# Expert-weight loads and residual stores moved from ScalarE's DMA queue to SyncE's, in an adaLN block with retention and a mixture of experts

## The chip, the cores and the metric

The kernel runs on one core of one Trainium2 chip. The metric is the device time of one launch in microseconds (us). The core has five instruction streams that run side by side and meet at semaphores: TensorE (PE), VectorE (DVE), ScalarE (ACT), GpSimd (POOL) and SyncE (SP), which does nothing but wait and issue DMAs. ACT, SP and POOL each issue DMAs into a queue of their own (q10, q1 and q0 in the profile); 16 DMA engines serve them all.

## What is computed

The input x has 4 batches of 512 tokens of 256 features. An adaLN modulation (shift, scale and gate, two sets) is made from a small conditioning matrix c. Then, with the reference's names cut down:

```python
mod = (silu(c) @ wmod).reshape(4, 6, 1, 256)
h = layernorm(x) * (1 + ca) + sa
q, k, v = h @ wq + bq, h @ wk + bk, h @ wv + bv         # 16 heads of 16
scores = einsum('bhnd,bhmd->bhnm', q, k) * dmask         # decay gamma**(n-m), causal
ret = scores @ v;  norm = group_norm(ret, per head) * gn_w + gn_b
x = x + ga * ((silu(h @ wg + bg) * norm) @ wo + bo)
h = layernorm(x) * (1 + cb) + sb
top2 of 8 experts by h @ gate_kernel, softmax weights
x = x + gb * sum over the two experts of  w * ((silu(h @ w0[e]) * (h @ w1[e])) @ wo[e])
```

An expert holds w0 and w1 (256 x 512 each) and wo (512 x 256), 512 KB each, 1.5 MB together; all eight are 12 MB of float32 and stay in SBUF in the tile `we`.

## The kernel before

**Stages.** Four passes, b = 0 to 3, make the attention of batch b and, beside it, the second half of batch p = b - 1: values and group norm of p, the output projection (`out_rows`, L1505), the residual update of `xs`, the second layer norm (`second_normed`, L715), its transposes (`turn_h2`), and, one pass later again, the router's choice. POOL then scatters the token rows of batch p - 1, sorted by expert, to a buffer in DRAM: 8 indirect DMAs of 128 rows a batch (`scatter`, L570). A row is 521 floats: the features, 8 weights, the token's number and the gate gb. After the passes come 39 tiles of 128 sorted rows. For each, SP loads the rows (`load_rows`, L434), PE multiplies by the expert's weights, and POOL adds the result to the output in DRAM with an indirect DMA (L612). The first 9 tiles (`EARLY`) are made while the last batches are still routed; PE waits once, ahead of the first tile, until all expert weights are there (`pe.wait_ge(we_in, 16 * 3 * E)` behind `b = B - 1`, after `values(B - 1, 1)` and `turn_rows(0, 0)`).

**Order.** All of it is written out by hand: each engine has one list of steps, and semaphores hold them together. PE's and DVE's or ACT's use of PSUM banks goes by two rings, `front` and `tail`; `front.full` counts filled banks, so a wait on `front.filled(b, "g1")` is a wait until PE has made the second half of the gate projection of pass b. In one pass PE goes: q0, router and the first half of `values` for the batch before, q1, k0, second half of `values` (this sets `pv_done`), k1, group-norm averages, v and k rows, g0, states, g1, `out_rows`, scores, `from_states` (L1465), `turn_x` for the next batch, `turn_h2`. In pass 3, g1 comes after `values(3, 1)`.

**What DMA each queue issues.** SP: the inputs, the four modulation rows out to DRAM (`gsc_dram`, `gb_dram`, after `modrow_ready`) and back as broadcasts (`load_ga`, `load_sbcb`, `fill_gb`), then `load_rows` and eight pad tiles. ACT: the small vectors; `load_expert(0)` and `(1)` at the end of the keys of pass 0; `load_expert(2b)` behind `queries(b, 0)` and `load_expert(2b + 1)` behind `keys(b, 0)` in pass b; `store_x(p)`, the 512 KB of the residual of batch p, to the output, behind `features(b + 1)`; `store_x(3)` between tiles 2 and 3. The residual has to be in the output before POOL adds to it: POOL waits for `x2_out` ahead of its first addition and for `x2_last` ahead of its tenth.

**Who uses what SP brings.** `load_ga(b)` feeds POOL's `scale_wo(b)` (L548) and `add_bias(b)`, whose end is `x1_ready`; `load_sbcb(b)` feeds POOL's `modulate(b)` (L537, L540), whose end is `h2_ready`; `fill_gb(b)` feeds ACT's `gb_copies(b)` (L720). `fill_gb(b)` waits until the scatters of batch b - 1 have landed, and so does ACT's `second_normed(b)`, since both write `h2`, which the scatters read.

**Aliases.** Expert 7's place in `we` holds `wmod` and expert 6's the modulation rows at the start, which is why `load_expert(6)` waits for `gb_out`.

Of the kernel before, what the change touches and what calls it, by code (L numbers as in the profile page):

```python
# [29 lines left out]
P = 128  # L30
B, S, D = 4, 512, 256
# [3 lines left out]
NC = S // P  # L35
# [17 lines left out]
SETS = 2  # L53
# [72 lines left out]
def adaln_block(nc, x, wq, bq, wk, bk, wv, bv, wg, bg, wo, bo, gn_w, gn_b, gamma,  # L126
                gate_k, w0, w1, wo_e, c, wmod, out):
    ctx = ExitStack()
    with ctx:
# [17 lines left out]
        xs = sb("xs", [P, B * NC, D])  # L147
        wq_s, wk_s, wv_s, wg_s, wo_s = (sb(n, [P, FT, D]) for n in ("wq_s", "wk_s", "wv_s", "wg_s", "wo_s"))
        gate_s = sb("gate_s", [P, FT, E])
        we = sb("we", [P, E, WE])  # L150
# [113 lines left out]
        front = Ring(front_items(), ps[2:6], sem("front_full"), {"act": sem("front_act"), "dve": sem("front_dve")})  # L264
        tail = Ring(tail_items(), ps[6:8], sem("tail_full"), {"act": sem("tail_act"), "dve": sem("tail_dve")})


        def sems(names):
            return [sem(n) for n in names.split()]

        c_in, wmod_in, wmod_late, vec_in, gam_in, bv_in, bo_in, w_in, wg_in, wo_in, we_in, gb_rows, gb_copied = sems(
            "c_in wmod_in wmod_late vec_in gam_in bv_in bo_in w_in wg_in wo_in we_in gb_rows gb_copied")
# [7 lines left out]
        gb_out, gsc_out, tmpl_out, tmpl_zero = sems("gb_out gsc_out tmpl_out tmpl_zero")  # L280
        wob_ready, bog_ready, x1_ready = sems("wob_ready bog_ready x1_ready")
# [3 lines left out]
        pv_done, st_masked, state_ready = sems("pv_done st_masked state_ready")  # L285
        gn_stat, gn_full, gn_dev, gn_ab, ro_ready, prod_ready = sems(
            "gn_stat gn_full gn_dev gn_ab ro_ready prod_ready")
        x2_out, x2_last, shift2, h2n_ready, h2m_ready, h2_ready, row_ready = sems(
            "x2_out x2_last shift2 h2n_ready h2m_ready h2_ready row_ready")
# [49 lines left out]
        out_v = out[0:NTOK, :].rearrange("(b t p) d -> b p t d", p=P, t=NC)  # L339
        wk_v = lambda w: w.rearrange("(k p) n -> p k n", p=P)  # L340
        wmod_v = wk_v(wmod)
        we_v = [(0, w0, FT, F), (FT * F, w1, FT, F), (2 * FT * F, wo_e, KF, D)]
# [16 lines left out]
        def wait(eng, pair):  # L359
            if pair is not None:  # L360
                eng.wait_ge(pair[0], pair[1])
# [14 lines left out]
        @block.sync  # L376
        def _(sp):
            def load_x(b):
                sp.dma_start(xs[:, b * NC:(b + 1) * NC, :], x_v[b]).then_inc(x_in[b], 16)

            sp.dma_start(c_s, c).then_inc(c_in, 16)
            load_x(0)
            sp.dma_start(wmod_s[:, :, 0:2 * D], wmod_v[:, :, 0:2 * D]).then_inc(wmod_in, 16)
            for s, d in ((wq_s, wq), (wk_s, wk), (wv_s, wv)):
                sp.dma_start(s[:, :, :], wk_v(d)).then_inc(w_in, 16)
            sp.dma_start(wmod_s[:, :, 2 * D:6 * D], wmod_v[:, :, 2 * D:6 * D]).then_inc(wmod_late, 16)
            sp.dma_start(wg_s[:, :, :], wk_v(wg)).then_inc(wg_in, 16)
            for b in range(1, B):
                load_x(b)
            sp.dma_start(wo_s[:, :, :], wk_v(wo)).then_inc(wo_in, 16)  # L390
            sp.dma_start(gate_s[:, :, :], wk_v(gate_k)).then_inc(wo_in, 16)

            sp.wait_ge(modrow_ready, 1)
            for m in range(3):
                sp.dma_start(gsc_dram[:, m * D:(m + 1) * D], modrow[32 * m:32 * m + B, :]).then_inc(gsc_out, 16)
            sp.dma_start(gb_dram, modrow[96:96 + B, :]).then_inc(gb_out, 16)
            sp.wait_ge(gsc_out, 16 * 3)

            def load_ga(b):
                sp.dma_start(ga_bc[:, b % 2, :], gsc_dram[b, 0:D].partition_broadcast(P)).then_inc(ga_in[b % 2], 16)  # L400

            def load_sbcb(b):
                sp.dma_start(sbcb[:, :], gsc_dram[b, D:3 * D].partition_broadcast(P)).then_inc(sbcb_in, 16)

            load_ga(0)
            load_sbcb(0)
            load_ga(1)

            def fill_gb(b):

                if b:
                    sp.wait_ge(scattered, SCATTERS * b)
                sp.dma_start(h2[:, 0, GB:ROW], gb_dram[b].partition_broadcast(P)).then_inc(gb_rows, 16)


            for b in range(1, B):
                p = b - 1
                sp.wait_ge(pv_done, SETS * b)
                if b + 1 < B:
                    sp.wait_ge(x1_ready, b)  # L420
                    load_ga(b + 1)
                if p >= 1:
                    sp.wait_ge(h2_ready, p)
                    load_sbcb(p)
                if p == 0:
                    sp.wait_ge(gb_out, 16)
                fill_gb(p)

            def load_rows(i, s):

                r = sp.value_load(table(i)[0:1, 0, bass.ds(i, 1)], min_val=0, max_val=PAD_ROW)
                if not (isinstance(i, int) and i < 2):
                    sp.wait_ge(row_used, i - 1)
                sp.dma_start(rows[s % 2], routed[bass.ds(r, P), :]).then_inc(row_in[s % 2], 16)  # L434

            sp.wait_ge(tab_ready, 2)
            sp.wait_ge(scattered, SCATTERS * (B - 2))
            for i in range(EARLY):
                load_rows(i, i)
                if i == 1:  # L440
                    sp.wait_ge(h2_ready, B - 1)
                    load_sbcb(B - 1)
                if i == 4:
                    fill_gb(B - 1)
                if i == 7:

                    sp.wait_ge(tmpl_ready, 1)
                    sp.dma_start(routed[PAD_ROW:PAD_ROW + P, :], tmpl).then_inc(tmpl_out, 16)
                    sp.wait_ge(pad_ready, 1)
                    for e in range(E):  # L450
                        r = sp.value_load(padi[0:1, e:e + 1], min_val=0, max_val=PAD_ROW - P)
                        sp.dma_start(routed[bass.ds(r, P), :], tmpl).then_inc(pad_out, 16)
            sp.wait_ge(tab_ready, 4)
            sp.wait_ge(tmpl_out, 16)
            sp.wait_ge(pad_out, 16 * E)
            sp.wait_ge(scattered, SCATTERS * B)
            loads = (N_TILES - EARLY) // 4
            with sp.Fori(0, loads) as j:
                for s in range(EARLY, EARLY + 4):
                    load_rows(4 * j + s, s)  # L460
            for i in range(EARLY + 4 * loads, N_TILES):
                load_rows(i, i)
            sp.wait_ge(x2_last, 16)
            sp.wait_ge(x2_out, 16 * (B - 1))
            sp.wait_ge(gb_out, 16)
            sp.wait_ge(added, 16 * N_TILES)
# [175 lines left out]
        def _(act):  # L642
# [76 lines left out]
                act.wait_ge(gb_rows, 16 * (b + 1))  # L719
                a.copy(h2[:, 1:NC, GB:ROW], h2[:, 0:1, GB:ROW].broadcast_to([P, NC - 1, D])).then_inc(gb_copied, 1)  # L720

            def load_expert(e):
                for o, w, k, n in we_v:
                    act.dma_start(we[:, e, o:o + k * n].rearrange("p (k n) -> p k n", k=k),
                                  w[e].rearrange("(k p) n -> p k n", p=P)).then_inc(we_in, 16)

            def store_x(b):
                wait(act, tail.drains(b, "wo23"))
                act.dma_start(out_v[b], xs[:, b * NC:(b + 1) * NC, :]).then_inc(x2_last if b == B - 1 else x2_out, 16)

            def top_tanh(b):
                act.wait_ge(vd_ready, b + 1)
                a.activation(vt[:, :], vd[:, :], ACT.Tanh, scale=0.5).then_inc(vt_ready, 1)
# [7 lines left out]
            for b in range(B):  # L741
                p, final = b - 1, b == B - 1
                queries(b, 0)
                if b == B - 1:
                    act.wait_ge(gb_out, 16)
                if b:
                    load_expert(2 * b)
                if p >= 1:
                    top_tanh(p - 1)
                queries(b, 1)  # L750
                if b == 0:
                    a.mul(bgh_s[:, :], bg_s, 0.5).then_inc(bgh_ready, 1)
                    act.wait_ge(bgh_ready, 1)
                keys(b, 0)
                if b:
                    load_expert(2 * b + 1)
                keys(b, 1)
                if b == 0:
                    load_expert(0)
                    load_expert(1)  # L760
                if p >= 1:
                    gb_copies(p - 1)
                if p >= 0:
                    group_normed(p)
                    act.wait_ge(prod_ready, FT * p + FT)
                gate(b, 0)
                if not final:
                    normed(b + 1)
                    gate(b, 1)
                if p >= 0:  # L770
                    second_normed(p)
                if not final:
                    features(b + 1)
                if p >= 0:
                    store_x(p)
                if p >= 0:
                    if p == 0:
                        act.wait_ge(mod2_ready, 2)
                    h2_features(p)
            b = B - 1  # L780
# [40 lines left out]
            act_step(1, 1)  # L821
            second_normed(b)
            act_step(2, 2)
            store_x(b)
            h2_features(b, [0])
            act_step(3, 3, between=lambda: h2_features(b, [1]))
            top_tanh(b)
# [943 lines left out]
```

## Time and profile before

| | before |
|---|---|
| device time, median of 3 runs | 408.87 us (407.44 to 409.67) |
| the profiled execution's own time | 409.67 us |
| its span, first to last instruction | 408.0 us |
| mean granted TensorE clock | 0.972 |
| PE busy | 364.8 us (89%) |
| DVE busy | 255.9 us (63%) |
| POOL busy | 229.1 us (56%) |
| ACT busy | 171.2 us (42%) |
| DMA | 49.05 MB, mean 120 GB/s |

The busy time of an engine leaves out the instructions that only issue a DMA; on the timeline they stand under ACTq, SPq or POOLq with their own duration. A timeline row gives start, duration, engine, line and operation; "x3" is a merged run of three, and the bracket at its end is how long the engine had been idle before it and what ended that ("issue": nothing that the profile shows). The chain of waits is followed back from the last instruction, so what stands on it is what the end waited for. The granted clock is in shares of full speed; 0.50 is the lower level of 1.2 GHz.

### The profile page before, as it was taken

To read this page: it belongs to the slowest core of one execution; us is meant where nothing else is said; L and a number is where in the kernel's file an instruction comes from. 1 tells how busy PE (TensorE), PEld (TensorE's weight loads), DVE (VectorE), ACT (ScalarE), POOL (GpSimd) and SP (SyncE) were. 2 spreads that over 40 slices of the span, in tenths; PEclk is the share of its full clock that TensorE was granted. 3 is DMA by queue.
4 is the path that set the end of the run, shared out by engine and by line. 5 is a ranking of instruction groups with operands and counts; after the bars stand their busy time and mean duration, and the time that the engine had idled before them with its cause. 6 is when DMAs were issued, how large, how long until landed. Compare 5 with 4: busy or idle time off the path is not lost.

```text
span 408.0 us, 11447 instructions
## 1 busy us (share of the span) xinstructions
PE 364.8 (89%) x3889; PEld 271.6 (67%) x3890; DVE 255.9 (63%) x726; ACT 171.2 (42%) x262; POOL 229.1 (56%) x172
## 2 busy tenths in 40 slices
PE   3897899899998798894998899999999999999980
PEld 3464657676765576553664588888888888888860
DVE  6458527756954885751474577777777777777740
ACT  3334246444453313312321355555555555555520
POOL 3112520654781737073556377777777777777751
PEclk9999899999999989896999999999999999999997
DMA  6855090165456442155279434343333333333222
GB/s 231 286 178 187 3 322 17 47 213 211 153 174 226 158 133 64 60 183 157 41 196 322 94 69 80 78 78 78 78 78 78 77 75 66 67 74 73 50 26 26
DMA packets 32322, 49.05 MB, mean 120 GB/s; under 512 B 3198, under 2 KB 18972, under 8 KB 32284
## 3 DMA queue, kind: packets, MB, share of 16 engines
q1 hardware_dynamic: 12968, 19.92, 17.2%
q0 software_dynamic: 8176, 13.65, 14.9%
q10 hardware_dynamic: 11140, 14.96, 10.8%
q8 instruction: 26, 0.43, 0.5%
q14 instruction: 12, 0.10, 0.1%
HBM read 30.35 MB, written 18.16 MB: 119 GB/s over the span
## 4 chain that ended last, share of the span: by engine, by line
PE 67%; DVE 8%; issue 7%; ACT 5%; DMA 5%; POOL 3%; SPq 2%; POOLq 0%; ACTq 0%; DVEq 0%
PE ps L1686 15%; PE ps L1391 9%; PE ps L1667 6%; PE ps L1666 6%; PE ps L1670 6%; PE ps L1678 3%; PE ps L1505 3%; PE ps L1657 3%; PE ps L1410 3%; PE ps L1480 2%; DMA out_dram<-wg_s,qd 2%; PE ps L1573 2%; PE ps L1444 2%; POOL routed L570 2%; DVE sm L1017 2%
## 5 line engine op out<-in xcount | busy, mean ns | idle before, releaser
L602 POOL TENSOR_TENSOR w_lo<-we,w_hi 128x1024 fp32r<-128x1024 f32 x30 | 74.2, 2472 | 25.4 <-ACT w_hi L806 25.4
L1686 PE MATMUL ps<-we,qeo 128*128 x312 | 77.4, 392 | 6.5 <-ACT qeo L791 6.2
L1686 PEld LDWEIGHTS ps<-we,qeo 128*128 128x128 f32 x312 | 58.3, 193 | 24.8 <-issue 17.2
L791 ACT COPY qeo<-ps 128x512 f32<-128x512 f32 x39 | 22.8, 586 | 105.0 <-PE ps L1678 105.0
L612 POOL DMA_INDIRECT out_dram<-wg_s,qd x30 | 47.0, 1568 | 34.6 <-issue 13.3
L570 POOL DMA_INDIRECT routed<-h,idx x32 | 32.8, 1025 | 20.1 <-DVE idx L1131 11.2
L1292 DVE TENSOR_TENSOR w_halves<-we,w_halves 128x1024 fp32r<-128x1024 f32 x30 | 36.8, 1225 | 7.9 <-ACT w_halves L806 7.9
L1657 PE MATMUL ps<-we,xn 128*128 x72 | 36.2, 627 | 0.1
L1272 DVE SCALAR_TENSOR_TENSOR sm<-sm,ps 128x512 f32<-128x512 f32 x39 | 26.5, 680 | 12.9 <-ACT sm L796 12.9
L1264 DVE CAST rT_halves<-ps 128x256 fp32r<-128x256 f32 x30 | 12.7, 424 | 34.0 <-PE ps L1573 34.0
L806 ACT CAST w_hi<-we 128x1024 fp32r x30 | 31.6, 1053 | 0.0
L806 ACT CAST w_halves<-we 128x1024 fp32r x30 | 31.4, 1048 | 0.0
L1666 PE MATMUL ps<-w_halves,rT_halves 128*128 128x512 f32 x60 | 29.2, 487 | 0.0
L1279 DVE TENSOR_TENSOR sm<-sm,ps 128x512 f32<-128x512 f32 x39 | 26.6, 681 | 0.7 <-PE ps L1657 0.4
L1666 PE MATMUL ps<-w_hi,rT_halves 128*128 128x512 f32 x60 | 26.1, 436 | 0.0
L1678 PE MATMUL ps<-ident,sm 128*128 128x128 f32 x156 | 23.5, 273 | 0.3 <-DVE sm L1279 0.3
L1667 PE MATMUL ps<-w_hi,rT_halves 128*128 128x512 f32 x60 | 23.6, 394 | 0.0
L1667 PE MATMUL ps<-w_halves,rT_halves 128*128 128x512 f32 x60 | 23.6, 394 | 0.0
L1678 PEld LDWEIGHTS ps<-ident,sm 128*128 128x128 f32 x156 | 19.1, 140 | 6.7 <-issue 2.1
L796 ACT ACTIVATE sm<-ps 128x512 f32<-128x512 f32 x39 | 23.6, 604 | 0.0
L715 ACT ACTIVATE h<-xs,nmr,rs 128x256 f32<-128x256 f32 x16 | 8.3, 590 | 32.1 <-POOL nmr L514 17.4
L1017 DVE TENSOR_TENSOR sm<-ps,dmask 128x512 f32<-128x512 f32 x32 | 19.8, 682 | 1.7 <-PE ps L1444 1.6
(228 smaller groups left out, 709.0 us busy)
## 6 DMA issues: line engine op xcount, KB each, us to landing
rowbuf<-routed SPq DMA_DIRECT2D x39, 260.5 KB, 2.9
we<-in_ffn_w_kernel_dram ACTq DMA_DIRECT2D x16, 512.0 KB, 4.2
we<-in_ffn_wo_kernel_dram ACTq DMA_DIRECT2D x8, 512.0 KB, 6.6
routed<-z SPq DMA_DIRECT2D x9, 260.5 KB, 4.2
xs<-in_attn_x_dram SPq DMA_DIRECT2D x4, 512.0 KB, 11.9
out_dram<-xs ACTq DMA_DIRECT2D x4, 512.0 KB, 3.4
we<-in_wmod_dram SPq DMA_DIRECT2D x1, 1024.0 KB, 10.0
sbcb<-gsc_dram SPq DMA_DIRECT2D x4, 256.0 KB, 4.4
```

Of the source, the lines that this page charges most:

```text
L570: g.indirect_dma_start(routed, bass.IndirectOffsetOnAxis(ap=idx[:, k, t:t + 1], axis=0), h2[:, t, :], None).then_inc(scattered, 16)
L602: g.tensor_tensor(w_lo[1], expert_up(e, 1), w_hi[1].bitcast(F32), ALU.subtract)\
L612: g.indirect_dma_start(out, bass.IndirectOffsetOnAxis(ap=meta[s % 4][:, TOK - D:TOK - D + 1].bitcast(I32), axis=0), ey[s % 2], None, compu ...
L806: a.copy(w_hi[which], expert_up(e, which)).then_inc(w_hi_ready[which], 1)
L1017: v.tensor_tensor(sm[:, u, j, :, :, :, :].rearrange("p t f q n -> p t (f q n)"), front.bank(b, n)[:, :].rearrange("p (t m) -> p t m", t=2) ...
L1292: v.tensor_tensor(w_lo[0], expert_up(e, 0), w_hi[0].bitcast(F32), ALU.subtract)\
L1391: last = mm(front.bank(b, n)[:, :], s[:, k, ft * P:(ft + 1) * P], hT[:, k, :], start=k == 0, stop=k == FT - 1)
L1657: last = mm(up_ps[s % 2][which][:, :], rT[s % 2][:, k, :], weights(e, (which * FT + k) * F, F), start=k == 0, stop=k == FT - 1)
L1666: mm(dst, rT_hi[s % 2][:, k, :], w_hi[which][:, k * F:(k + 1) * F], start=k == 0, stop=False)
L1667: mm(dst, rT_lo[s % 2][:, k, :], w_hi[which][:, k * F:(k + 1) * F], start=False, stop=False)
L1678: last = tr(ps[5][:, k * P:(k + 1) * P], ein[s % 2][:, k * P:(k + 1) * P], ident[:, :])
L1686: last = mm(down_ps, eit[s % 2][:, k, :], weights(e, 2 * FT * F + k * D, D), start=k == 0, stop=k == KF - 1)
```

## The change

The functions `load_expert` and `store_x` move from ACT's list to SP's, with `sp.dma_start` in place of `act.dma_start`; all 24 expert loads and all 4 residual stores leave ACT. The bytes, the destinations and the semaphores they increment are the same. Their places in SP's list:

- Experts 0 and 1 behind `load_ga(1)`, which is behind the round trip of the modulation rows; the wait on `front.filled(0, "q0")` stands ahead of them.
- In pass b = 1 to 3, experts 2b and 2b + 1 together behind the wait on `pv_done` (the end of `values(b - 1, 1)`).
- Then a new wait, on `front.filled(b, "g1")` (in pass 3 `"g0"`), and behind it the rest of the pass: `store_x(b - 2)` where there is one, `load_ga(b + 1)`, `load_sbcb(b - 1)` and `fill_gb(b - 1)`.
- `store_x(2)` behind `load_rows(1)`, `store_x(3)` behind `load_rows(3)`.

```diff
+            def load_expert(e):
+                for o, w, k, n in we_v:
+                    sp.dma_start(we[:, e, o:o + k * n].rearrange("p (k n) -> p k n", k=k),
+                                 w[e].rearrange("(k p) n -> p k n", p=P)).then_inc(we_in, 16)
...
+            def store_x(b, done_sem):
+                wait(sp, tail.drains(b, "wo23"))
+                sp.dma_start(out_v[b], xs[:, b * NC:(b + 1) * NC, :]).then_inc(done_sem, 16)
...
-            for b in range(1, B):
+            for b in range(B):
                 p = b - 1
-                sp.wait_ge(pv_done, SETS * b)
-                if b + 1 < B:
-                    sp.wait_ge(x1_ready, b)
-                    load_ga(b + 1)
-                if p >= 1:
-                    sp.wait_ge(h2_ready, p)
-                    load_sbcb(p)
-                if p == 0:
+                if b == 0:
+                    sp.wait_ge(front.full, front.filled(b, "q0"))
+                else:
+                    sp.wait_ge(pv_done, SETS * b)
+                if b == B - 1:
                     sp.wait_ge(gb_out, 16)
-                fill_gb(p)
+                load_expert(2 * b)
+                load_expert(2 * b + 1)
+                if p >= 0:
+                    sp.wait_ge(front.full, front.filled(b, "g0" if b == B - 1 else "g1"))
+                    if p >= 1:
+                        store_x(p - 1, x2_out)
+                    if b + 1 < B:
+                        sp.wait_ge(x1_ready, b)
+                        load_ga(b + 1)
+                    if p >= 1:
+                        sp.wait_ge(h2_ready, p)
+                        load_sbcb(p)
+                    fill_gb(p)
...
             for i in range(EARLY):
                 load_rows(i, i)
                 if i == 1:
+                    store_x(B - 2, x2_out)
                     sp.wait_ge(h2_ready, B - 1)
                     load_sbcb(B - 1)
+                if i == 3:
+                    store_x(B - 1, x2_last)
...
-                if b == B - 1:
-                    act.wait_ge(gb_out, 16)
-                if b:
-                    load_expert(2 * b)
...
-                if b:
-                    load_expert(2 * b + 1)
                 keys(b, 1)
-                if b == 0:
-                    load_expert(0)
-                    load_expert(1)
...
-                if p >= 0:
-                    store_x(p)
...
             act_step(2, 2)
-            store_x(b)
             h2_features(b, [0])
```

## Rows read from the trace of the kernel before

**Rows 1.** The page, part 4: shares of the chain that ended last.
```profile
PE 67%; DVE 8%; issue 7%; ACT 5%; DMA 5%; POOL 3%; SPq 2%; POOLq 0%; ACTq 0%; DVEq 0%
```
**Rows 2.** Timeline of ACT: start, duration, what; passes 0 and 2.
```profile
17.90 1.44 ACT L675 ACTIVATE qeo<-ps,bqp,par 128x512 f32<-128x512 f32 x2
...
82.30 0.90 ACTq L724 DMA_DIRECT2D we<-in_ffn_w_kernel_dram  x2
82.88 0.77 ACT L675 ACTIVATE qeo<-ps,bqp,par 128x512 f32<-128x512 f32 x1
...
83.54 0.78 ACT L675 ACTIVATE qeo<-ps,bqp,par 128x512 f32<-128x512 f32 x1
...
110.92 2.07 ACT L715 ACTIVATE h<-xs,nmr,rs 128x256 f32<-128x256 f32 x4 [5.33 <-DMA routed<-h,idx]
```
**Rows 3.** The chain of waits, pieces in order of time, around one residual store.
```profile
113.76 0.78 ACT hT L665
114.54 0.14 ACTq L729
114.69 0.53 ACT hT L665
```
**Rows 4.** Timeline of SP: start, duration, what.
```profile
34.34 22.91 SPq L400 DMA_DIRECT2D ga_bc<-gsc_dram  x2
...
91.44 0.43 SPq L403 DMA_DIRECT2D sbcb<-gsc_dram  x1
110.86 0.32 SPq L413 DMA_DIRECT2D h<-gb_dram  x1
```
**Rows 5.** Timeline of PE: starts and ends of the steps in question, and its stalls.
```profile
41.94 1.05 PE L1465 MATMUL ps<-qd,parts 32*32 32x64 f32 x50 [1.63 <-issue]
...
89.28 1.76 PE L1480 MATMUL ps<-sm,vx 64*32 64x64 f32 x128
...
101.40 1.98 PE L1391 MATMUL ps<-hT,wg_s 128*128 128x512 f32 x4
...
126.07 0.65 PE L1480 MATMUL ps<-sm,vx 64*32 64x64 f32 x39 [0.51 <-issue]
...
142.72 5.29 PE L1505 MATMUL ps<-wob,sm 128*128 128x256 f32 x16
...
158.23 1.88 PE L1391 MATMUL ps<-hT,wg_s 128*128 128x512 f32 x4
```
**Rows 6.** Timeline of PE, short stretches: a stall in pass 3, and out_rows in pass 2.
```profile
142.07 0.43 PE L1444 MATMUL ps<-qeo,kT 32*64 32x128 f32 x3 [1.62 <-issue]
...
103.22 3.62 PE L1505 MATMUL ps<-wob,sm 128*128 128x256 f32 x16
```
**Rows 7.** Timeline of POOL: last scatters of passes 2 and 3, and modulate(1).
```profile
106.68 0.96 POOL L570 DMA_INDIRECT routed<-h,idx  x1 [0.30 <-issue]
...
115.28 2.18 POOL L537 TENSOR_TENSOR h<-h,sbcb 128x1024 f32<-128x1024 f32 x1
142.90 0.96 POOL L570 DMA_INDIRECT routed<-h,idx  x1 [0.30 <-issue]
```
**Rows 8.** Stretches: length, busy times, granted clock, DMA share, GB/s.
```profile
40.00:42.00 2.00, 0.37 (x25) 0.23 (x18) 2.00 (x4) 0.00 (x0) 0.00 (x0) 1.00 0.00 0
84.00:88.00 4.00, 4.00 (x135) 2.47 (x131) 3.08 (x24) 1.22 (x4) 1.96 (x2) 1.00 0.98 349
98.00:110.00 12.00, 11.21 (x271) 7.76 (x273) 10.02 (x26) 5.63 (x11) 8.38 (x9) 1.00 0.48 180
142.00:146.00 4.00, 3.93 (x13) 2.92 (x14) 2.94 (x7) 0.00 (x0) 1.55 (x2) 0.57 0.39 142
```
**Rows 9.** DMA issues of 56 to 66 us, then 108 to 118: KB, us to landing.
```profile
h<-gb_dram SPq DMA_DIRECT2D x1, 128.0 KB, 6.4
...
h<-gb_dram SPq DMA_DIRECT2D x1, 128.0 KB, 2.9
```
**Rows 10.** DMA queues of 82 to 96 us, then 96 to 111: packets, MB, share.
```profile
q10 hardware_dynamic: 2154, 3.16, 64.7%
...
q0 software_dynamic: 640, 2.13, 37.1%
```

More of the change, by code:

```diff
@@ L720, in gb_copies @@
                 a.copy(h2[:, 1:NC, GB:ROW], h2[:, 0:1, GB:ROW].broadcast_to([P, NC - 1, D])).then_inc(gb_copied, 1)
[L722 to L729, printed above, removed]
             def top_tanh(b):
```

## The prediction

> **What bounds the kernel now.** I read the page's chain first, for whose time the end waited on. PE has 67% of it and the queues of ACT, which the change empties, 0% [rows 1]. So nothing large can come from ACT by itself, and the question is what the moved transfers meet. I next read ACT's timeline, for how its DMA issues lie beside its activations [rows 2], and the pieces of the chain around one issue [rows 3]. Then SP's timeline, for when its present steps run [rows 4], and PE's, for the steps that the new waits name and for stalls that nothing explains [rows 5, 6]. Last the scatters on POOL [rows 7], and what the DMA engines do in the stretches where loads arrive or leave [rows 8 to 10]. The reader should see three things there: the passes run at the pace of PE with short stalls; the DMA engines alternate between nearly full and idle; and one landing, that of a batch's scatters, is close to the path (ACT's `second_normed(1)` at 110.92 us was released by it).
>
> **ACT's 28 issues leave.** The two half-queries of one pass take 1.44 us with no issue beside them (17.90 us), and in pass 2 they run from 82.88 to 84.31 us, 1.43 us, with issues at 82.30 and 83.23 beside them [rows 2]. The issue goes on while the engine computes. The only piece that the chain gives to an issue is 0.14 us, between the two halves of a feature copy [rows 3]. That pattern occurs in passes 1 and 2, so the gain lies between 0 and 0.3 us. I take -0.1.
>
> **SP's issues arrive.** 28 issues of 0.3 to 0.5 us (rows of that kind on ACT and SP, [rows 2, 4]) are some 14 us of SP's time over four passes, and SP waits most of that time: the two gate loads spanned 22.9 us because the second waited. Nobody waits on SP between its passes, as the next paragraphs check step by step. Cost 0. Had SP no such room, six issues would hold what follows by 3 us.
>
> **Pass 0: experts 0 and 1.** Now issued at about 24 us, afterwards behind `load_ga(1)`, which is issued first at 34.34 us [rows 4]. The round trip ahead of it should be shorter without the loads, so I put the issues at 32 to 36 us. 3.16 MB [rows 10] at 349 GB/s [rows 8] are 9.1 us, so the engines are full from about 34 to 43 us. They were idle at 40 to 42 us [rows 8], and there PE has a stall of 1.63 us with no releaser [rows 5], on the chain. I read it as PE waiting for its own instructions, which come by DMA too. What a full DMA side does to a small transfer on another queue: the 128 KB broadcast of SP landed in 6.4 us under ACT's expert loads and in 2.9 us with little beside it [rows 9]. So the stall could grow by 0 to 3.5 us; a shorter one has no source here. The other stall of that kind, with scatters flowing, is 1.62 us [rows 6], as long as the one beside idle engines; that is the nearer row, so I take +0.5. What is late behind it is everything in pass 1.
>
> **Pass 1: experts 2 and 3.** They go from 50 and 55 us to the end of `values(0, 1)`, 57 us, and land by about 67. The new wait on g1 (68.4 us by the same pattern as the g1 row of pass 2, [rows 5]) holds `load_ga(2)` and `fill_gb(0)`, now at 57 us, by 11 us. POOL reads the first in pass 2 behind the scatters [rows 7], at 110 us, and ACT the second behind the keys of pass 2, at 94 us. Both have over 20 us of cover. Cost 0; the bounds are a few tenths of PE time either way for less or more traffic beside `values`. I take 0.
>
> **Pass 2: experts 4 and 5, `store_x(0)`, `load_ga(3)`, `load_sbcb(1)`, `fill_gb(1)`.** This is the one place where the moved work lands on something tight. `values(1, 1)` ends at 91.04 us [rows 5]. Loads flow from about 92.5 us and, alone, until 101.6. The scatters of batch 0 flow from 98 to 110 us at 180 GB/s and fill 0.48 of the engines [rows 8]. g1 is done at 103.38 us [rows 5], and then the 512 KB of `store_x(0)` and 384 KB of broadcasts follow, now issued at 79 and 91 us. In sum 3.16 + 2.13 [rows 10] + 0.92 = 6.2 MB from 92.5 us, at 349 GB/s 17.8 us, until 110.3 us. That is when the scatters end now, so the room is just used up. `fill_gb(1)` at 110.86 us marks the landing, 4.2 us after the last scatter began [rows 4, 7], and releases `second_normed(1)` at 110.92, which ends at 112.99 [rows 2]. ACT's next step starts at 113.76 [rows 3], so 0.77 us of a delay is free. Low bound 0 (no gain: POOL's pace of 1.3 us a scatter holds, not the landing rate). High bound: the last landing is late by the 3.5 us of [rows 9], less 0.8, so +2.7 us. I take +0.3, since the expert loads are past when the last scatters go. `load_sbcb(1)`, issued near 104.5 us, needs to land by 115.28 us [rows 7]; even 6.4 us gives 111. Without that cover, `modulate(1)` and the query decay behind it on POOL would slip.
>
> The trace has the scatters in 640 packets for 2.13 MB and the loads in 2154 for 3.16 MB [rows 10], that is 3.3 KB and 1.5 KB each. The Trainium skill ("DMA: Bandwidth & Descriptors", Queues, rings and completion order) says that each DMA engine takes turns between its queues, packet by packet. By that the scatters would get 69% of 349 GB/s, 240, beside the loads, more than the 180 they use, and this term would be 0 instead of 0.3, but the 6.4 us row speaks against so mild a sharing.
>
> **Pass 3: experts 6 and 7, `store_x(1)`.** They go from 117 to 126 us to about 127.5, behind `values(2, 1)`, and flow until about 138, into the scatters of batch 1. The stretch before 127 loses its traffic: the stall of 0.51 us at 126.07 us [rows 5] may shrink or stay, -0.5 to 0; I take -0.2. The stretch after it gets more: the stall of 1.62 us at 142.07 [rows 6] may grow by 0 to 3.5 us, since `store_x(1)` (behind g0) and the scatters both flow; I take +0.4. The last scatter begins at 142.90 us [rows 7] and lands 4 us later; `second_normed(2)` waits for POOL until 151.7, so 4 us of delay are free. The wait for all expert weights stands ahead of g1 at 158.23 us [rows 5], 20 us after the last of them lands. Cost 0.
>
> **The stores of the tail.** `store_x(2)` goes from 151.7 to about 150 us. `store_x(3)` comes forward from 186.5 us to the end of the residual update, about 174.5, beside the first scatters of batch 2 rather than their landing. SP waits there for a condition that is met before `load_rows(4)` may go (178.3 us), so nothing is queued up. 0.5 MB are 1.5 us of full engines, 10 us ahead of the landing that counts. Cost 0, bounds -0.3 to +0.3.
>
> **Sum.** -0.1 + 0.5 + 0.3 - 0.2 + 0.4 = +0.9 us on the profiled execution's 409.67 us (span 408.0 and 1.67 around it). That execution was the slowest of three, 0.80 above their median of 408.87, so for the median I forecast 408.87 + 0.9 = 409.8 us.
>
> **Rivals.**
> - *Slower: loads beside scatters and instruction fetches.* It is the delay of small transfers by full engines, with the price of [rows 9]. For it: three places now quiet get traffic. Against it: the two stalls of equal length in idle and busy stretches [rows 5, 6]. It decides once the landing of batch 0's scatters is late by more than 0.8 us. If half of each upper bound comes true (1.75 + 1.35 + 1.75) that is +4.8 us, 413.7; one of the three alone at its whole bound makes some 412. Chance 0.25.
> - *Faster: the traffic gone from before 127 us, and a lower-clock stretch with it.* PE's granted clock is 0.57 in 142 to 146 us [rows 8], behind the stall of 1.62 us [rows 6], and `out_rows` takes 5.29 us there against 3.62 in pass 2 [rows 5, 6]. Without stall and drop, 1.62 + 1.67 + 0.5 = 3.8 us go, 405.1 us. Against it: traffic there grows rather than falls. 0.12, with smaller gains that end below 406.8.
> - *The issues of ACT were worth more than the chain shows.* Six of 0.5 us per pass, if all of it were on the path, would be 14 us over four passes and give 395 us. Activations ran on beside the issues [rows 2], so 0.02.
> - *The opposite clock case.* The same drop of 1.67 us, added in pass 2 by a longer wait there, gives 411.5 us: 0.06.
>
> **Chances.** A difference within 0.5% (2.0 us) is about what a measurement of this kernel can't tell from none (its three runs span 2.2 us), so 406.8 to 410.9 us counts as the same. Same, my forecast, 0.55; slower, the first rival with the fourth, 0.31; faster, the second with the third, 0.14. The likeliest case alone spans 408 to 411; the range reaches to half of the upper bounds above and to part of the clock gain below: 407.0 to 413.2.
>
> **What would show it.** Right: ACT's activations at the same distances as now; the expert loads on SP's queue at about 34, 57, 91 and 127 us; `second_normed(1)` within 1 us of where it is relative to pass 2's g1; POOL's scatters at the same pace. Wrong: PE stalls of over 2.5 us at `from_states` in pass 0 or at the scores of pass 3; a late scatter landing, seen as ACT idle ahead of `second_normed(1)` for over 7 us; PE waiting for weights ahead of the last g1; or a clock drop in a pass that has none now.

## The result, and the profile after

The changed kernel takes 423.07 us (median; 422.52 to 423.67), the kernel before 408.83 (407.44 to 409.67): ratio 1.035, 95% interval 1.032 to 1.038. That is 14.2 us slower, and outside the forecast's range of 407.0 to 413.2. Its profiled execution, which all rows of it come from, took 424.81 us, with a span of 423.1 us, 15.1 more than the span before; it counts as a slow one and is not in the median, but its mean granted clock of 0.937 is like that of the four others (0.933 to 0.952; 0.972 in the kernel before).

Of the page after, the span, the busy times, the two hardware queues (packets, MB, share of 16 engines) and the chain:

```profile
span 423.1 us, 11448 instructions
PE 373.8 (88%) x3889; PEld 278.0 (66%) x3890; DVE 257.2 (61%) x726; ACT 171.5 (41%) x262; POOL 229.5 (54%) x172
...
q1 hardware_dynamic: 23656, 34.60, 27.4%
...
q10 hardware_dynamic: 452, 0.28, 0.2%
...
PE 67%; issue 8%; DVE 8%; ACT 4%; DMA 4%; POOL 3%; SPq 2%; POOLq 0%; ACTq 0%; DVEq 0%
```

The traffic did move from ACT's queue (q10) to SP's (q1), and no new waiting engine is on the chain: beside [rows 1] only "issue" grew, from 7% to 8% of a longer span, and PE is busy 9.0 us longer with the same 3889 matmuls. So PE lost time in two ways: in gaps without a releaser, and in running the same work more slowly. PE's timeline shows both. First four rows of the kernel before that [rows 5, 6] do not have:

```profile
45.31 1.86 PE L1384 MATMUL ps<-ident,xn 128*128 128x128 f32 x8
48.05 1.98 PE L1391 MATMUL ps<-hT,wq_s 128*128 128x512 f32 x4 [0.87 <-ACT hT L665]
...
109.87 1.06 PE L1465 MATMUL ps<-qd,parts 32*32 32x64 f32 x52 [0.79 <-issue]
...
113.09 1.16 PE L1384 MATMUL ps<-ident,xn 128*128 128x128 f32 x8 [0.42 <-DVE sm L1017]
```

and the same steps in the changed kernel:

```profile
43.46 1.70 PE L1465 MATMUL ps<-qd,parts 32*32 32x64 f32 x50 [3.25 <-issue]
...
48.04 1.94 PE L1384 MATMUL ps<-ident,xn 128*128 128x128 f32 x8
50.84 3.78 PE L1391 MATMUL ps<-hT,wq_s 128*128 128x512 f32 x4 [0.87 <-ACT hT L686]
...
108.77 3.62 PE L1505 MATMUL ps<-wob,sm 128*128 128x256 f32 x16
...
117.92 1.71 PE L1465 MATMUL ps<-qd,parts 32*32 32x64 f32 x52 [3.14 <-issue]
...
122.50 1.70 PE L1384 MATMUL ps<-ident,xn 128*128 128x128 f32 x8
...
130.91 3.53 PE L1391 MATMUL ps<-hT,wq_s 128*128 128x512 f32 x4
...
156.85 0.69 PE L1444 MATMUL ps<-qeo,kT 32*64 32x128 f32 x3 [4.37 <-issue]
...
157.81 5.46 PE L1505 MATMUL ps<-wob,sm 128*128 128x256 f32 x16
```

The three stalls of passes 0, 2 and 3 were 1.63, 0.79 and 1.62 us; they are 3.25, 3.14 and 4.37 us. That is 6.7 us. The rest is PE at the lower clock behind or around them: q0 of pass 1 takes 3.78 us instead of 1.98, and q1 of pass 3 (130.91 us) 3.53. Step by step the lag against before is 2.7 us at the end of pass 0 (48.04 to 45.31), 5.6 at `out_rows` of pass 2 (108.77 to 103.22), 9.4 at the end of pass 2 (122.50 to 113.09) and 15.1 at `out_rows` of pass 3 (157.81 to 142.72). Some 2.6 us of it, between the end of pass 2 and the scores of pass 3, stand beside no stall that grew: q1 at the lower clock (1.5 us) and a wait of PE for DVE behind `values(2, 1)` (1.24 us instead of 0.46). The 15.1 us stay to the end; the 39 expert tiles neither add nor give back.

What the DMA engines did meanwhile (length, busy times, granted clock, DMA share, GB/s), in the kernel before and in the changed one:

```profile
36.00:42.00 6.00, 2.37 (x130) 2.09 (x134) 5.28 (x16) 1.81 (x4) 1.58 (x2) 1.00 0.15 46
136.00:142.00 6.00, 3.59 (x175) 2.38 (x173) 5.50 (x19) 1.27 (x2) 4.78 (x5) 1.00 0.58 220
```

```profile
36.00:42.00 6.00, 3.01 (x126) 2.63 (x126) 5.29 (x16) 1.01 (x2) 1.58 (x2) 0.71 0.99 349
42.00:48.00 6.00, 4.54 (x114) 3.98 (x114) 2.20 (x11) 0.00 (x0) 4.16 (x5) 0.50 0.03 8
148.00:154.00 6.00, 3.61 (x175) 2.38 (x173) 5.50 (x19) 1.26 (x2) 4.78 (x5) 1.00 0.94 310
```

The stretch with the stall of pass 0 went from a share of 0.15 to 0.99, that of pass 3 from 0.58 to 0.94, and that of pass 2 from 0.48 (104 to 110 us) to 0.95 (110 to 116 us).

The profile lists instruction fetches as queues of their own; the single packets of 16 KB (0.02 MB) on q8 are those that I read as PE's. In 0.1 us stretches one can see when each moves. Beside the stall of pass 0 it is the stretch from 39.1 us in the kernel before:

```profile
q8 instruction: 1, 0.02, 81.8%
```

and the one from 40.9 us in the changed kernel:

```profile
q8 instruction: 1, 0.02, 68.0%
```

Read against the start of the run of small matmuls (in passes 0 and 2: 64 for the scores, 112 for `from_states`, 64 for the scores again; in pass 3 the 64 for the scores, which follow 112 others that began 1.4 us earlier) and against PE's restart, the six cases of these two executions give one picture:

| kernel, pass | run of small matmuls starts | packet moves | PE goes on | stall |
|---|---|---|---|---|
| before, 0 | 38.00 | 39.1 | 41.94 | 1.63 |
| changed, 0 | 37.20 | 40.9 | 43.46 | 3.25 |
| before, 2 | 106.77 | 106.9 | 109.87 | 0.79 |
| changed, 2 | 112.31 | 115.4 | 117.92 | 3.14 |
| before, 3 | 139.03 | 138.9 | 142.07 | 1.62 |
| changed, 3 | 151.06 | 154.5 | 156.85 | 4.37 |

PE goes on 2.4 to 3.2 us after its packet has moved, in both kernels. What changed is when it moves: between 0.1 us ahead of the run and 1.1 us into it before, 3.1 to 3.7 us into it after. The Trainium skill ("Runtime: NRT & Kernel Launch", Instruction fetch mechanics) says that an engine's instructions are refilled in 16 KiB blocks of 256, the next fetched by DMA while the current one executes, and that this is mostly hidden. The packets of 0.02 MB agree; the stalls of up to 4.37 us are where it was not hidden. The 256 agrees too: in the kernel before, 72 + 8 + 48 = 128 matmuls, each with its weight load, lie between one stall and the next:

```profile
153.09 0.96 PE L1480 MATMUL ps<-sm,vx 64*32 64x64 f32 x72 [0.96 <-issue]
153.98 1.09 PE L1515 MATMUL ps<-ident,h 128*128 128x128 f32 x8
155.00 0.72 PE L1480 MATMUL ps<-sm,vx 64*32 64x64 f32 x48
156.98 1.04 PE L1480 MATMUL ps<-sm,vx 64*32 64x64 f32 x80 [1.25 <-issue]
```

I call 256 instructions a block from here on.

### The profile page after: what moved, and what is told of

It is laid out like the page before. It is cut to its first block, busy times and chain, and to the rows that moved or that the text cites. A ratio compares the mean times of both kernels' runs of the same rounds, so it can differ in the third digit from the quotient of the medians.

```text
span 423.1 us, 11448 instructions
## 1 busy us (share of the span) xinstructions
PE 373.8 (88%) x3889; PEld 278.0 (66%) x3890; DVE 257.2 (61%) x726; ACT 171.5 (41%) x262; POOL 229.5 (54%) x172
## 4 chain that ended last, share of the span: by engine, by line
PE 67%; issue 8%; DVE 8%; ACT 4%; DMA 4%; POOL 3%; SPq 2%; POOLq 0%; ACTq 0%; DVEq 0%
PE ps L1686 14%; PE ps L1391 9%; PE ps L1670 6%; PE ps L1667 6%; PE ps L1666 6%; PE ps L1678 3%; PE ps L1505 3%; PE ps L1657 3%; PE ps L1410 3%; PE ps L1444 2%; PE ps L1480 2%; DMA out_dram<-wg_s,qd 2%; POOL routed L591 2%; PE ps L1573 2%; PE ps L1465 1%
```

## The experiments

Theory A in the expectations is that picture: what counts is which bytes flow while PE runs small matmuls. Theory B is that SP's queue as such costs, C that late scatter landings hold ACT, D that the expert loads alone are to blame. Ratios are to the kernel before, run beside each group of four; its medians there were 409.63, 409.34, 413.37 and 409.67 us, so times of different groups compare by their ratios only. Differences are from the kernel before, if not said otherwise, and the code is shown without the switches by which the runs share one file.

Each stall is read from one execution of a run, and stalls vary with nothing changed around them. With experts 0 and 1 at their old time, that of pass 0 was between none (the executions of runs 3 and 4) and 1.63 us; with nothing released at g1, that of pass 2 was 0.70 to 1.35 us; with nothing moved near it, that of pass 3 was 1.33 to 1.92 us.

**1. Same queue, old times.** Loads by SP, behind the same PE steps as ACT's were:

```diff
+            sp.wait_ge(front.full, front.filled(0, "k1"))
+            load_expert(0)
+            load_expert(1)
             sp.wait_ge(modrow_ready, 1)
...
+                sp.wait_ge(front.full, front.filled(b, "q0"))
...
+                load_expert(2 * b)
+                sp.wait_ge(front.full, front.filled(b, "k0"))
+                load_expert(2 * b + 1)
                 sp.wait_ge(pv_done, SETS * b)
```

> All 24 expert loads on SyncE's queue, but issued at the times they have in the kernel before (behind q0 and k0 of each pass, behind k1 in pass 0); stores stay on ScalarE. Theory A (the cost is when the loads flow: PE's instruction packets queue behind full DMA engines at the stretches of small matmuls): 409 us, ratio 0.995 to 1.005, stalls at 42, 110 and 142 us of 1.6, 0.8 and 1.6 us as before. Theory B (the cost is the queue: loads and SyncE's or PE's small transfers share something on SyncE's side): 415 to 423 us, stalls over 3 us as in the changed kernel.

409.14 us, ratio 0.999 (0.994 to 1.004). All loads on SP's queue cost nothing, which puts B out for the loads; for the stores run 14 does.

**2. Experts 0 and 1 late, alone.** SP issues them behind `load_ga(1)`, as in the change.

> Only experts 0 and 1 move to SyncE, behind load_ga(1); all else as before. Theory A: the stall in from_states of pass 0 grows from 1.6 to about 3.3 us, with the lower clock behind it; +4.5 us in all, 413.3 us, the later passes unchanged. Theory B: about a quarter of the 14 us, +3.5, with no stall tied to from_states. Theory C (scatter landings hold ScalarE): 0, 409 us.

415.15 us, ratio 1.014 (1.004 to 1.024). The DMA share in 36 to 42 us is 1.03, the packet moves at 41.4 us, and the stall of pass 0 is 4.09 us. That execution was the slowest of the four, at 419.20 us, and has two new stalls in `values` as well (1.58 and 1.09 us), which A did not expect. One pass's change of time costs 1.4%, as A said; the interval also holds B's figure, which the first run excludes. C said 409 us and is out.

**3. Experts 6 and 7 late, alone, on SP; 4. the same on ACT**, behind `gb_copies(1)`:

```diff
                 sp.wait_ge(pv_done, SETS * b)
+                if b == B - 1:
+                    sp.wait_ge(gb_out, 16)
+                    load_expert(2 * b)
+                    load_expert(2 * b + 1)
```

> Only experts 6 and 7 move, to SyncE behind values(2, 1); all else as before. Theory A: the stall at the last scores of pass 3 (1.6 us) grows by 2 to 3 us: 411 to 412 us. Theory B: +3.5. Theory C (scatter landing): the scatters of batch 1 land late but second_normed(2) has 4 us of cover: 409 us.

> Experts 6 and 7 stay on ScalarE's queue but are issued behind gb_copies(1) in pass 3, some 3 us later than in the run with SyncE; about 1 us of ScalarE's issue time may show. Theory A: the stall of pass 3 grows as with SyncE's queue: 411 to 413 us. Theory B (queue): as before, 409 to 410 us.

On SP 409.74 us, ratio 1.001 (0.997 to 1.006), stall 1.28 us: my expectation of 411 to 412 missed. On ACT, later by some 3.6 us against PE's steps, 410.53 us, 1.004 (0.999 to 1.009), stall 3.38 us: the stall came, the 411 to 413 us did not, as the time is the same within its interval (this execution had no stall in pass 0). The DMA share in 136 to 140 us is over 1 in both (1.01 and 1.05). With SP the loads are over soon after 137 us, the scatters behind them fill the engines, and the packet moves at 139.2, 0.1 us ahead of the scores; with ACT the loads still flow at 141 us and the packet moves 2.4 us into the scores. So a full share alone does not make the packet late. As the two differ in queue and in time, they do not say by themselves that the queue has no part; run 1 does. Nor do late experts 6 and 7 on SP by themselves explain the 4.37 us. Something else flowed there.

**5. The stores alone.** Loads stay on ACT; the stores go to SP with the wait on g1 (g0 in pass 3), the broadcasts behind them:

```diff
                 sp.wait_ge(pv_done, SETS * b)
+                if p >= 1:
+                    sp.wait_ge(front.full, front.filled(b, "g0" if b == B - 1 else "g1"))
+                    store_x(p - 1, x2_out)
```

> Only the four residual stores move to SyncE, with the new wait on g1 (g0 in pass 3), so that 512 KB and the broadcasts behind them start just as PE enters out_rows and the small matmuls; all loads stay on ScalarE at their old times. Theory A (what flows while PE runs small matmuls decides, whichever transfer it is): the stall of pass 2 grows from 0.8 to 3 us and that of pass 3 from 1.6 to 4 us; 414 to 417 us. Theory D (the expert loads are the cause, the stores harmless): 409 us, stalls as before.

415.51 us, ratio 1.011 (1.006 to 1.016). In pass 3 SP issues at 138.55 us, PE starts its scores at 140.69:

```profile
138.55 0.39 SPq L388 DMA_DIRECT2D out_dram<-xs  x1
138.99 0.58 SPq L419 DMA_DIRECT2D sbcb<-gsc_dram  x1
```

```profile
140.69 1.43 PE L1494 MATMUL ps<-qeo,kT 32*64 32x128 f32 x61
145.54 0.69 PE L1494 MATMUL ps<-qeo,kT 32*64 32x128 f32 x3 [3.42 <-issue]
```

768 KB released at g0, beside the scatters that flow there anyway, double the stall of 1.62 us, without any expert load near it. D is out. The stall of pass 2 is 1.61 us, less than A's 3.

**6. All loads late, stores on ACT, no wait on g1.**

> All eight experts at the times of the change on SyncE's queue, stores on ScalarE at their old times, no wait on g1. Theory A: the pass 0 cost is there (+4 to +5.5 us), pass 2 and 3 nearly as before because the loads are through before the small matmuls: 414 us. Theory D: nearly all of the change's time, 421 to 423 us.

413.67 us, ratio 1.010 (1.005 to 1.015), stalls 2.90, 1.35 and 1.63 us. The loads cost through pass 0; in passes 2 and 3 they are through in time.

**7. The changed kernel with experts 0 and 1 early.**

```diff
+            sp.wait_ge(front.full, front.filled(0, "k1"))
+            load_expert(0)
+            load_expert(1)
             sp.wait_ge(modrow_ready, 1)
```

> The changed kernel with experts 0 and 1 alone back at their old time (behind k1 of pass 0, still on SyncE's queue). Theory A: pass 0 as in the kernel before, the rest of the change's cost stays: 418 to 419 us, the stall of 3.25 us in pass 0 back at 1.6, those of passes 2 and 3 still above 3. Theory D: the same here.

416.00 us, ratio 1.013 (1.002 to 1.024), stalls 1.35, 1.88 and 3.54 us. Half to two thirds of the cost went, more than expected, and the stall of pass 2, which I had expected to stay above 3 us as nothing changes beside it, came out at 1.88.

**8. to 10. The instruction stream shifted.** No transfer changes. 64 idle increments behind `mod_columns`, then 16 and 32 at the start of PE's stream:

```diff
+            for _ in range(64):
+                pe.sem_inc(pad_sem, 1)
```

> The kernel before with 64 idle semaphore increments put into PE's stream while PE waits for the first transposes (about 8 to 11 us). If the stalls are PE running out of fetched instructions, the place where the stream stalls moves: in from_states of pass 0 it comes about 32 matmuls (64 instructions) earlier than the 62nd, likewise in passes 2 and 3; time 406 to 411 us. If the stalls belong to a place in the work (a bank, a semaphore, a DMA event), they stay behind the 62nd, 60th and 61st matmul.

PE's timeline in pass 3 of the run with 64:

```profile
145.25 0.89 PE L1497 MATMUL ps<-qeo,kT 32*64 32x128 f32 x35 [1.92 <-issue]
155.89 1.25 PE L1533 MATMUL ps<-sm,vx 64*32 64x64 f32 x104 [0.56 <-issue]
```

In [rows 6] 3 matmuls were left behind the stall at the scores; now 35 are. Behind that of the next `values`, 72 became 104. 64 instructions are 32 matmuls with their weight loads: the stall sits at a place in the instruction stream, not in the work. The stall of pass 0 is not in the list any more, but the time is 418.11 us, 1.019 (1.009 to 1.028), since the increments themselves held PE 6.25 us at the start.

> The kernel before with 16 idle semaphore increments of about 0.09 us at the very start of PE's stream, where PE waits 4.1 us for its first operand, so that they cost nothing. The stalls come 8 matmuls earlier than before (behind the 54th of from_states in pass 0, behind the 53rd of the scores in pass 3). Time 406 to 411 us.

> The same with 32 increments: stalls 16 matmuls earlier than before. If a page of instructions then ends outside a run of small matmuls, a stall goes and 1 to 3 us with it: 405 to 409 us; else 409.

With 16 ahead of PE's first wait, 11 matmuls are left at the scores of pass 3, with 32, 19: 8 and 16 more, as counted. 412.67 us, 1.004 (0.999 to 1.009), and 415.27 us, 1.008 (1.003 to 1.012): a shift moves stalls and bought nothing. The run with 32 has none in pass 0, yet it is slower, not faster as I had expected.

**11. Everything on SP at the old times.** As 1., and `store_x(b - 2)` between the two experts of pass b.

> All 24 loads and all 4 stores on SyncE's queue, as in the change, but without the wait on g1: the loads at their old times, store_x(b - 2) between the two experts of pass b. Theory A (only the time at which bytes flow counts): 407 to 411 us, the same as before, 3 to 4% under the changed kernel, stalls of pass 0, 2 and 3 about 1.5, 1 and 1.7 us. Theory B (the queue): over 415 us.

419.04 us beside 413.37, ratio 1.014 (1.008 to 1.021). I expected 1.00; this missed. The trace shows a stall of 2.23 us in `values(1, 1)`, where run 1 has 0.28, both with the block's end after the same 40 matmuls:

```profile
92.25 0.66 PE L1529 MATMUL ps<-sm,vx 64*32 64x64 f32 x40
95.14 1.09 PE L1529 MATMUL ps<-sm,vx 64*32 64x64 f32 x88 [2.23 <-issue]
```

The DMA share in 93 to 95 us is 1.02, and a packet moves at 92.7 us, 0.5 us into the run; PE goes on 2.4 us later. So `values`, 128 small matmuls, is such a stretch too, and 512 KB more in front of the second expert were enough to reach it. My list of places to keep free was too short. By its time alone the run fits theory B (over 415 us) for the stores as well; run 14, with all 28 issues on SP, decides that.

**12. A stall made where there was none.** Experts 2 and 3 behind g1 of pass 1:

```diff
+                    sp.wait_ge(front.full, front.filled(1, "g1"))
+                    load_expert(2)
+                    load_expert(3)
```

> The kernel before, with experts 2 and 3 issued by SyncE behind g1 of pass 1, so that 3 MB flow through out_rows, scores and from_states of the one pass that has no stall in any run so far. Theory A: a stall appears there, 1 to 3 us, perhaps with lower clock behind it: 411 to 414 us. If the instruction packet of pass 1 is early enough to survive the wait, the stall stays under 0.5 us and the time at 409.

415.95 us beside 413.37, ratio 1.007 (1.003 to 1.012).

```profile
75.37 1.05 PE L1494 MATMUL ps<-qeo,kT 32*64 32x128 f32 x27 [0.56 <-DVE sm L1067]
79.39 2.11 PE L1494 MATMUL ps<-qeo,kT 32*64 32x128 f32 x37 [2.96 <-issue]
```

The DMA share in 71 to 79 us is 1.01; the packet moves at 76.9 us and PE goes on at 79.39, 2.5 us later, as in the table. This is the most direct of the runs: the only pass that had no stall gets one of 2.96 us from 3 MB in the wrong place.

**13. The changed kernel again; 14. the same transfers kept off.** 13 is the changed kernel as it is. 14 keeps all 28 issues on SP and experts 2 to 7 behind `pv_done`; differences from the changed kernel:

```diff
+            sp.wait_ge(front.full, front.filled(0, "k1"))
+            load_expert(0)
+            load_expert(1)
...
-                    sp.wait_ge(front.full, front.filled(b, "g0" if b == B - 1 else "g1"))
-                    if p >= 1:
-                        store_x(p - 1, x2_out)
...
+                if b == B - 2:
+                    sp.wait_ge(front.full, front.filled(b + 1, "hT1"))
+                    store_x(0, x2_out)
+                    store_x(1, x2_out)
```

> The changed kernel once more, on the chip on which the next three run, so that they have a common measure. All theories: ratio 1.03 to 1.04 to the kernel before; stalls over 3 us in from_states of pass 0 and 2 and at the scores of pass 3.

> Every load and store on SyncE's queue as in the change, experts 2 to 7 behind pv_done as in the change, but nothing is released at g1 any more: experts 0 and 1 behind k1 of pass 0, the broadcasts ahead of the loads, store_x(0) and (1) behind the transposes that end pass 2, store_x(2) behind h2_ready. Theory A: the stalls of passes 0, 2 and 3 are back at 1.4, 1.0 and 1.5 us and the time is that of the kernel before, ratio 0.995 to 1.01. If more than the stretches of small matmuls is at work, 1.015 to 1.03 stays.

13: 422.58 us, ratio 1.030 (1.022 to 1.039). 14: 411.39 us, 1.003 (0.998 to 1.008). Nine tenths of the cost are gone with the queue and all bytes unchanged, and B is out for the stores too. The trace of 14 does not show the stalls that I expected (1.4, 1.0 and 1.5 us): they are 0.59, 1.56 and 2.76 us. It is of an execution of 417.81 us, far above the median, so what the stalls are in the faster ones stays open.

The profiled execution of 13 was a lucky one, 415.05 us; the five others took 420.45 to 424.20. Of the three stalls of over 3 us that I expected it has one, of 4.11 us in pass 3. That of pass 2 is 1.06 us, with the engines just as full (a share of 1.00 in 104 to 110 us) and the packet at 109.1 us, 1.2 us into the run. In pass 0 there is none:

```profile
36.57 1.63 PE L1444 MATMUL ps<-qeo,kT 32*64 32x128 f32 x64 [2.34 <-ACTq L713]
38.13 2.94 PE L1465 MATMUL ps<-qd,parts 32*32 32x64 f32 x112
41.00 1.62 PE L1444 MATMUL ps<-qeo,kT 32*64 32x128 f32 x64
```

and its instruction packet moved at 36.1 us, before the run of small matmuls, though the engines were as full (0.92 in 36 to 42 us). One program, two executions: with the packet at 36.1 no stall, with it at 40.9 one of 3.25 us. The two also say what the stalls leave unexplained: this execution's three stalls are together 1.1 us longer than those of the kernel before, and its span is 5.3 us longer (413.3 to 408.0).

**15. What a gap costs.** 36 idle increments in the middle of `from_states(0)`, no transfer changed.

> The kernel before with 36 idle semaphore increments (about 3.2 us in which no matmul runs) in the middle of from_states of pass 0, with no change to any transfer. It asks what a gap of PE costs beyond itself. If the granted clock falls behind a gap whatever made it: the clock is 0.5 for some 8 us behind it, q0 of pass 1 takes 3.8 us instead of 2.0, and the time is +4.5 to +5.5 us. If the low clock of the changed kernel came from something else: +3.2 us.

421.75 us, ratio 1.027 (1.019 to 1.035), +11 us; I expected +5. The gap came out at 5.29 us instead of 3.2. It does not look like increments alone: an instruction packet moves in it, at 44.2 us, and PE goes on 2.5 us later, as behind the stalls. The stall of this place is still there ahead of it, 1.01 us long. PE, and the stretch behind the gap (clock and DMA share are the figures ahead of GB/s):

```profile
46.75 1.51 PE L1519 MATMUL ps<-qd,parts 32*32 32x64 f32 x48 [5.29 <-issue]
```

```profile
48.00:54.00 6.00, 5.11 (x84) 4.16 (x76) 2.48 (x4) 1.56 (x2) 1.95 (x1) 0.50 0.01 3
```

The granted clock is at its lower level, 1.2 GHz, with the DMA engines idle. So the slow stretch needs no DMA traffic, and a gap of PE costs more than itself. PE is idle here for 5.29 + 1.01 us instead of 1.63, 4.7 us more, and the cost is 8.5 us by the spans (416.5 to 408.0) and 11.1 us by the ratio: 1.8 or 2.4 times. The 6.7 us that the three stalls grew by, times some 2, are 13 us, by that estimate most of the change. Two cautions. The 36 increments also shift the stream by 36 instructions, and shifts of 16 and 32 came with 0.4 and 0.8% in runs 9 and 10. And the factor is one place's: run 13's execution lost 5.3 us for 1.1 us of longer stalls.

**16. A try at beating both.** `store_x(2)` alone on SP, behind `h2_ready` of pass 3.

> A try at beating both: the kernel before with store_x(2) alone on SyncE behind h2_ready of pass 3, so that its 512 KB no longer flow beside values(3, 0) and values(3, 1). Theory A: the stalls of about 1.0 and 1.2 us in the two shrink by half, -1 us, 0.9975, less than can be told; they stay if those stalls belong to the page's length in small matmuls alone.

409.09 us, ratio 1.000 (0.996 to 1.004). No gain, and no version of these sixteen beats the kernel before. Its trace has something that theory A does not explain. Pass 0 is as in the kernel before, its stall is 0.61 us and the DMA share in 40 to 46 us is 0.01, yet the granted clock is 0.52 already in 38 to 40 us, ahead of the stall, and 0.50 in 40 to 46 us, and q0 of pass 1 is as slow as in the changed kernel:

```profile
48.03 3.78 PE L1440 MATMUL ps<-hT,wq_s 128*128 128x512 f32 x4 [0.87 <-ACT hT L705]
```

So the slow stretch of pass 0 also comes without a long stall.

## Why the prediction was wrong, point by point

- **ACT's issues cost nothing** (-0.1): held. They left the chain's reach and ACT's pairs of activations keep their 1.44 us.
- **SP's issues cost nothing; the queue is no matter**: held, run 1.
- **Pass 0** (+0.5 within 0 to 3.5): the mechanism was right, PE's instruction packet behind full engines. The value taken was wrong: the stall grew by 1.6 us here and by 2.5 in run 2, inside the bound, and the pass cost 5.5 us in run 2, outside it, since the bound had no clock in it. I chose it by comparing two stalls of 1.6 us, one beside idle engines and one with scatters flowing [rows 5, 6], and read "load does not matter". But the second stretch had a share of 0.58, in bursts with idle time between, and the packet moved 0.1 us before the run began. It was no test of full engines. The right row was the 6.4 against 2.9 us of [rows 9], which I had and used only as a bound.
- **Pass 1** (0): held, lag 2.7 to 4.5 us only from q0 at the lower clock.
- **Pass 2** (+0.3): the wrong object. I watched the scatters' landing. It did come later: 6.5 us after the last scatter began instead of 4.2 [rows 4, 7]:

```profile
112.57 0.96 POOL L591 DMA_INDIRECT routed<-h,idx  x1 [0.30 <-issue]
```

```profile
119.08 0.32 SPq L422 DMA_DIRECT2D h<-gb_dram  x1
```

  ACT then had 2.39 us to spare before the transposes, because PE was later still. So one of my signs of being wrong came (ACT idle for 7.86 us ahead of `second_normed(1)`), but it was not what cost. PE's own stall of 0.79 us in `from_states` of pass 2, with a block's end in it, I had left out of the sum; it grew by 2.35 us. Half of the step was in plain sight: I worked out that `store_x(0)` and the broadcasts flow from 103.4 us on and that the room is "just used up", and did not ask what PE runs then.
- **Pass 3, before 127 us** (-0.2): the stall of 0.51 us was not saved. It is gone from `values(2, 1)` and stands in `values(2, 0)` instead, at 130.44 us.
- **Pass 3, after it** (+0.4 within 0 to 3.5): same mechanism, sized a seventh of what it was, +2.75. Experts 6 and 7 alone give nothing (run 3), the store and broadcast released at g0 alone 1.8 us (run 5), both together 2.75.
- **The clock** stood only in two rivals, as 1.67 us each. It belongs in the sum, where it was at nothing: PE was busy 9.0 us longer with the same matmuls, more than the 6.7 us of the stalls.
- **The first rival** (slower, delay of small transfers by full engines) is what happened. Its price of 413.7 us took half of each bound and no clock; all three bounds whole would still have given only 418.6, so the 423.07 lay beyond everything that I had added up. The step that failed is thus the sizing of one mechanism: +1.2 us for its three places, which took 6.7 us in the stalls of PE alone, with the lower clock left out of the sum, and three places treated as independent chances when one cause stood behind all three.
- The sentence on turns between queues (the Trainium skill, "DMA: Bandwidth & Descriptors", Queues, rings and completion order) argued for a mild sharing, and its 69% took the packets of the trace for the rule's, which no run shows. For a single packet of 16 KB on a full engine it was not mild: 3 us late. What turns it waited for, no run shows.

What stays open: why the packet sometimes moves early under full engines (run 13 in passes 0 and 2, run 3), and what each slow stretch comes from. In the changed kernel the mean granted clock of 36 to 42 us is already 0.71 while its stall begins only at 40.2, and runs 13 and 16 have the slow stretch of pass 0 with a stall of none and of 0.61 us. So the runs show that the time at which the transfers flow makes the cost (runs 1, 12 and 14) and that the late packet makes the long stalls; how much of the clock's part the stalls make is not shown.

## What to carry to other kernels

A bulk load that no one waits for is not free: the engines' own instructions come through the same DMA engines. Where an engine runs hundreds of short instructions, look for stalls without a releaser; if a stall moves with inserted instructions, it is the end of a block of instructions, and nothing large should flow there. Which queue a transfer stands in did not matter; which instructions run beside it did. In a sum, give every cause one value for all its places, and give the clock a term of its own.

## What the runs showed of the hardware that I had not expected

- PE went on 2.4 to 3.2 us after the 16 KB packet moved, while 64 small matmuls took 1.2 us, and a stall of 1.63 us exists even beside an idle DMA side (a share of 0.00 in [rows 8]).
- Beside full engines that packet moved 2.6 to 3.5 us later into the run than in the kernel before, but not in every execution (run 13); a stall of 2.96 us appeared where there was none.
- 4.7 us more of idle PE cost 8.5 us by the spans and 11.1 us by the ratio, with the clock at its lower level behind it and the DMA engines idle.
- An idle semaphore increment on PE took some 90 ns (5.8 us for 64: the gap of 6.25 us less the 0.42 us that PE waits there in the kernel before).
